# First attention: the pair-exchanged q and k from a permutation product instead of a second projection

## The diff under test

For each of the four groups of q and k, J1 and J now make the plain product alone. VectorE copies bank 7 into an fp32r tile, multiplies bank 7 by the cosines, and takes what the copy lost (bank 7 minus copy) into a second fp32r tile. A new unit X then multiplies both by a 128 x 128 permutation, into bank 7 again, and VectorE goes on as before with the product by the sines, the sum and the split. T0 and T1 now stand each behind a unit of scores of their own, and J1, J and X of one group all behind one unit of scores. `wqk` is half as wide; the permutation is a new small input.

```diff
-    NJ = 8 if windowed else 4
-    weight = {"Z": 0, "S": 4 if windowed else 2, "O": 5, "O1": 5, "H": 2, "T": 2, "J1": 4, "J": 4, "V1": 4, "V": 4}
+    weight = {"Z": 0, "S": 4 if windowed else 2, "O": 5, "O1": 5, "H": 2, "T": 2, "J1": 4, "J": 4, "X": 2, "V1": 4, "V": 4}
     project = [(k, n, 1) for n in range(2) for k in ("V1", "V")] + [("T", 0, 2), ("T", 1, 2)] \
-        + [(k, j, 2) for j in range(NJ) for k in ("J1", "J")]
+        + [(k, j, 2) for j in range(4) for k in ("J1", "J", "X")[:3 if windowed else 2]]
...
                 if project and 4 * r + s >= (4 if windowed and project[0][2] == 2 else 1):
                     others.append(project.pop(0))
+                    if others[-1][0] == "T" and windowed:
+                        break
...
                     elif kind == "J":
                         dve.wait_ge(x_done, x + 1)
-                        if windowed and n % 2 == 0:
-                            dve.tensor_tensor(rows[:, 0, :], psum[:, 7, :], rope[:, 0, :], ALU.mult
-                                              ).then_inc(x_free, 1)
+                        if windowed:
+                            link(dve.tensor_copy(swapped[:, 0, :], psum[:, 7, :]))
+                            dve.tensor_tensor(rows[:, 0, :], psum[:, 7, :], rope[:, 0, :], ALU.mult)
+                            dve.tensor_tensor(swapped[:, 1, :], psum[:, 7, :], swapped[:, 0, :].bitcast(F32),
+                                              ALU.subtract).then_inc(x_free, 1)
+                            dve.wait_ge(x_free, x + 1)
                             return
...
+                    elif kind == "X":
+                        dve.wait_ge(x_done, x + 1)
+                        dve.tensor_tensor(rows[:, 1, :], psum[:, 7, :], rope[:, 1, :], ALU.mult).then_inc(x_free, 1)
+                        dve.wait_ge(x_free, x + 1)
+                        link(dve.tensor_tensor(rows[:, 0, :], rows[:, 0, :], rows[:, 1, :], ALU.add))
...
+                        split(rows[:, 0, :], n, b, done)
...
-                        g, swapped = (n // 2, n % 2) if windowed else (n, 0)
-                        col = (g // KD * (2 if windowed else 1) + swapped) * D + (g % KD) * P
+                        col = n * P
...
+                    elif kind == "X":
+                        bank7_free(x)
+                        for part in range(2):
+                            ins = pe.matmul(bank7, swap[:], swapped[:, part, :], start=(part == 0), stop=(part == 1))
+                        ins.then_inc(x_done, 1)
...
-        "a_qk": by_rows(np.concatenate([wq, wq[:, swap], wk, wk[:, swap]], 1), KD),
+        "a_qk": by_rows(np.concatenate([wq, wk], 1), KD),
```

More of the change, by code:

```diff
@@ L281, in attention @@
     ahead_of_all += maxima
-    BANK7 = "TJVH"
+    BANK7 = "TJXVH"
     x_units = lambda plan: sum(k in BANK7 for k, _, _ in plan)
-    LINKS = {"J": 1, "H": 1}
+    LINKS = {"J": 1, "X": 2, "H": 1}
     links = lambda plan: sum(LINKS.get(k, 0) + 2 * (k == "M" and n % UPT == UPT - 1) for k, n, _ in plan)
@@ L329, in attention @@
             gain = sb("gain", [P, 2, D])
+            swap_in, swap, swapped = sb("swap_in", [P, P]), sb("swap", [P, P], F32R), sb("swapped", [P, 2, SEQ], F32R)
+            loads += [(swap_in[:], w["swap"], weights_in)]
             loads += [(rope[:], w["rope"], weights_in), (gain[:], w["gain"], weights_in),
@@ L367, in attention @@
         chain = pr.sem("chain")
-        NW = 6 if windowed else 3
+        NW = 7 if windowed else 3
         LOADS = 16 * 2 * NPROD * 2
@@ L508, in _ @@
                     dve.wait_ge(weights_in, 16 * NW)
+                    dve.tensor_copy(swap[:], swap_in[:])
                     dve.tensor_copy(window_bf[:], rows[:, 0:2, :]).then_inc(window_ready, 1)
@@ L532, in unit @@
                     elif kind == "J":
-                        g = n // 2 if windowed else n
                         dve.wait_ge(x_done, x + 1)
-                        if windowed and n % 2 == 0:
-                            dve.tensor_tensor(rows[:, 0, :], psum[:, 7, :], rope[:, 0, :], ALU.mult
-                                              ).then_inc(x_free, 1)
+                        if windowed:
[4 more added lines that the diff above has]
+                            dve.wait_ge(x_free, x + 1)
@@ L539, in unit, with done @@
                             return
-                        if windowed:
-                            dve.tensor_tensor(rows[:, 1, :], psum[:, 7, :], rope[:, 1, :], ALU.mult
-                                              ).then_inc(x_free, 1)
+                        def done(ins):
+                            ins.then_inc(x_free, 1)
                             dve.wait_ge(x_free, x + 1)
[L544 to L555, removed]
@@ L557, in unit, with done @@
-                        if not first(it, c):
-                            dve.wait_ge(parts_out[g], b * 16)
-                        split(whole, g, b, done)
+                            dve.sem_inc(parts_ready, 1)
+                        if not first(it, c):
+                            dve.wait_ge(parts_out[n], b * 16)
+                        split(psum[:, 7, :], n, b, done)
+                    elif kind == "X":
[3 more added lines that the diff above has]
+                        link(dve.tensor_tensor(rows[:, 0, :], rows[:, 0, :], rows[:, 1, :], ALU.add))
+                        def done(ins):
+                            ins.then_inc(parts_ready, 1)
+                            dve.wait_ge(parts_ready, b * NPJ + n + 1)
+                        if not first(it, c):
+                            dve.wait_ge(parts_out[n], b * 16)
+                        split(rows[:, 0, :], n, b, done)
@@ L1809, in build @@
         attention(pr, "a_", True, y_res, stats2, stats["stat"],
-                  {"qk": a["a_qk"], "v": a["a_v"], "o": a["a_o"], "rope": a["rope"], "gain": a["ln1"],
+                  {"qk": a["a_qk"], "v": a["a_v"], "o": a["a_o"], "rope": a["rope"], "gain": a["ln1"], "swap": a["swap"],
                    "window": a["window"]}, cst, psum, qk_parts, input_statistics)
@@ L1866, in shape_constants @@
     return {"rope": rope.astype(np.float32), "window": window.astype(np.float32), "count": count.astype(np.float32),
-            "ident": np.eye(P, dtype=np.float32)}
+            "ident": np.eye(P, dtype=np.float32), "swap": np.eye(P, dtype=np.float32)[np.arange(P) ^ 1]}
 def layouts(i):
     i = {k.replace("L0_", ""): np.asarray(v) for k, v in i.items()}
-    swap = np.arange(D) ^ 1
     both = lambda g, b: np.ascontiguousarray(np.broadcast_to(np.stack([g, b])[None], (P, 2, D)))
```

## The program it belongs to

```python
def apply_rope(x, cos, sin):
    xr = x[..., 0::2]
    xi = x[..., 1::2]
    ...
    or_ = xr * c - xi * s
    oi_ = xr * s + xi * c
    return jnp.stack([or_, oi_], axis=-1).reshape(x.shape)

def attention(x, wq, wk, wv, wo):
    q = (x @ wq).reshape(b, s, N_HEADS, HEAD_DIM)
    k = (x @ wk).reshape(b, s, N_HEADS, HEAD_DIM)
    v = (x @ wv).reshape(b, s, N_HEADS, HEAD_DIM)
    q = apply_rope(q, cos, sin)
    k = apply_rope(k, cos, sin)
    mask = (j <= i) & (i - j <= WINDOW_PER_SIDE)
    scores = jnp.einsum('bqhd,bkhd->bhqk', q, k) * scale
    ...
    return out @ wo
```

## The kernel as it stood

| | |
|---|---|
| time, median of 3 runs | 2863.53 us (2839.98 to 2898.04) |
| profiled execution, its own time | 2854.65 us |
| profiled execution, its span | 2852.9 us |
| TensorE matmuls (PE) busy | 2320.9 us, 81% |
| VectorE (DVE) busy | 1528.1 us, 54% |
| ScalarE (ACT) busy | 937.9 us, 33% |
| products of q and k in the first attention (L646) | 256 records, mean 692 ns |

### One profiled run, no edit

One profiled execution on the slowest core, in us unless ns is written; L12 is line 12 of the kernel. 1 busy time (PEld: TensorE's weight loads), 2 busy tenths in 40 slices (PEclk: granted clock), 3 DMA queues, 4 the chain that ended last, 5 costly groups with the idle time before them and its releaser, 6 DMA issues. The chain is left out here.

```text
span 2852.9 us, 35859 instructions
## 1 busy us (share of the span) xinstructions
PE 2320.9 (81%) x11872; PEld 1478.0 (52%) x11872; DVE 1528.1 (54%) x3206; ACT 937.9 (33%) x1256; POOL 665.0 (23%) x602
## 2 busy tenths in 40 slices
PE   0788999989878884799995478888889933599997
PEld 0234444445557673688884133333333333488886
DVE  7444555545355554455553567777676434455553
ACT  0012222223421110355552014454444711355543
POOL 2011000110024332344552200000000026354543
PEclk9879999999988997899997659999997965799999
DMA  4534442243032101234324533332332051243422
GB/s 133 96 60 69 76 73 53 50 61 66 2 135 45 45 27 28 79 74 104 69 27 92 103 50 75 76 69 57 75 67 31 2 150 30 58 104 69 104 30 27
DMA packets 132644, 188.31 MB, mean 66 GB/s; under 512 B 36846, under 2 KB 82318, under 8 KB 128272
## 3 DMA queue, kind: packets, MB, share of 16 engines
q1 hardware_dynamic: 101776, 156.45, 24.2%
q0 software_dynamic: 30720, 29.99, 7.1%
HBM read 120.50 MB, written 69.60 MB: 67 GB/s over the span
## 5 line engine op out<-in xcount | busy, mean ns | idle before, releaser
L571 DVE TENSOR_REDUCE b_row_max<-banks 128x1 f32<-128x512 f32 x512 | 334.6, 687 | 123.9 <-PE banks L683 110.5
L492 ACT ACTIVATE b_probs<-banks 128x1024 f32<-128x1024 f32 x256 | 254.4, 1025 | 297.3 <-PE banks L719 296.0
L568 DVE TENSOR_REDUCE a_row_max<-banks 128x2 f32<-128x512 f32 (+1 forms) x256 | 157.6, 623 | 236.9 <-PE banks L677 232.7
L492 ACT ACTIVATE a_probs<-banks 128x1024 f32<-128x1024 f32 x128 | 130.1, 1024 | 360.7 <-PE banks L712 360.6
L683 PE MATMUL banks<-b_k_stack,b_q_stack 48*128 48x512 f32 x512 | 224.7, 543 | 26.8 <-DVE b_row_max L571 26.5
L683 PEld LDWEIGHTS banks<-b_k_stack,b_q_stack 48*128 48x128 f32 x512 | 86.7, 201 | 248.7 <-DVE b_row_max L571 220.8
L1299 PE MATMUL banks<-n_rowsT,n_fc_parts 128*128 128x512 f32 x768 | 182.8, 394 | 2.1 <-DVE n_rowsT L1199 2.1
L1299 PE MATMUL banks<-m_rowsT,m_fc_parts 128*128 128x512 f32 x768 | 182.3, 393 | 2.1 <-DVE m_rowsT L1199 2.1
L646 PE MATMUL banks<-a_zT,a_wqk 128*128 128x512 f32 x256 | 152.9, 692 | 31.7 <-DVE a_rows L537 20.3
L1314 PE MATMUL banks<-n_hid_parts,n_fc_parts 128*128 128x512 f32 x768 | 178.3, 391 | 0.0
L1314 PE MATMUL banks<-m_hid_parts,m_fc_parts 128*128 128x512 f32 x768 | 178.2, 391 | 0.0
(11 more groups left out here) (234 smaller groups left out, 4003.0 us busy)
## 6 DMA issues: line engine op xcount, KB each, us to landing
qk_parts<-a_parts SPq DMA_DIRECT2D x32, 512.0 KB, 2.8
m_fc<-in_fc SPq DMA_DIRECT2D x16, 1024.0 KB, 7.6
qk_parts<-b_parts SPq DMA_DIRECT2D x32, 512.0 KB, 2.8
n_fc<-in_fc SPq DMA_DIRECT2D x16, 1024.0 KB, 7.2
a_q_stack<-qk_parts SPq DMA_DIRECT2D x96, 128.0 KB, 5.6
a_k_stack<-qk_parts SPq DMA_DIRECT2D x96, 128.0 KB, 8.5
b_q_stack<-qk_parts SPq DMA_DIRECT2D x96, 128.0 KB, 4.4
b_k_stack<-qk_parts SPq DMA_DIRECT2D x96, 128.0 KB, 7.0
```

Of the source, the lines that this page charges most:

```text
L492: act.activation(probs[:, r % 2, s, :], psum[:, 2 + 2 * (n % 2):4 + 2 * (n % 2), :].rearrange("p a c -> p (a c)"), ACT.Exp, scale=SCALE).t ...
L568: ins = dve.tensor_reduce(row_max[:, i, h:h + 3:2], scores, AX.X, ALU.max)
L571: ins = dve.tensor_reduce(row_max[:, i, h:h + 1], psum[:, k % 2, :], AX.X, ALU.max)
```

## On the chip

Change in run time: +1.9%.

The changed kernel took 2903.33 us (median of 4 runs, 2894.05 to 2911.26) beside 2854.66 us for the kernel before (with a fourth run; 2863.53 us was the median of three). The ratio is 1.0191, 95% interval 1.0144 to 1.0239: slower, clear of the noise, though whether by more than 2% stays open. Ratios here are of fast runs alone (a slow run of the kernel before, 2898.04 us, is left out), so they differ a little from those of the medians. By the interval 41 to 68 us are lost where 6 us were to be won. The profiled execution took 2911.26 us. Its page answers to the table of before with these lines; the two digit rows, in tenths, are in 40 slices of the span.

The account below looks back on a forecast made before the run. TensorE's own time and holes in the first attention, at full clock, were taken as the bound. -5.9 + 6.7 - 1.8, about -1 us a step, -6 us over six steps, made 2857 us; 8 in 10 between 2822 and 2887.

Parts of the forecast that it names:

- TensorE sets the pace, at the full clock: First attention: in an 80 us stretch, about one step, TensorE is busy 72.04 us at full granted clock, VectorE 41.27 us.
- TensorE's work falls by 5.9 us a step: First attention: eight of sixteen J1/J units removed, 7.7 us a step; four X units added, about 1.8 us.
- X starts 3.24 us after J: Inside each group: VectorE begins 1.17 us after J began, then needs three operations of about 0.69 us before X.
- A wait of 1.7 us stays open for each X, 6.7 us a step: Between J and X: a hole of 2.28 us, into which the plan puts 0.8 of an M unit at 0.74 us each.
- The old waits for bank 7, 1.8 us a step, go: First attention: TensorE's old holes of this kind, 5.2 + 3.9 us over five steps, disappear.
- About -1 us a step in sum: First attention: -5.9 + 6.7 - 1.8 us a step, giving -6 us over the six steps that project.
- The sequences ahead of the loop are unchanged: Two sequences ahead of the loop, where little fills either chain, counted as unchanged: no gain or loss.
- The rival: First attention: no M fills the hole, bank 7 wait about 1.3 us a group; +6.4 us a step, eight times; no separate chance.

## Afterwards

### Why the prediction was wrong

The main cause of the measured outcome: in the changed first attention TensorE runs for much of the time at 1.2 instead of 2.4 GHz. Over 200 to 600 us the granted clock was 0.99 before and 0.78 after, and the first attention ended 67.8 us later (849.9 against 782.1 us). With six useless products put into each wait of TensorE before X in the loop, and nothing taken out, the clock was 0.99, the first attention ended at 762.6 us and the kernel took 2836.6 us instead of 2903.3 us. X started 3.23 us after J in both, so the gain did not come from a shorter chain. It is not a matter of one execution either: over the whole kernel the granted clock was 0.868 to 0.871 in all four runs of the changed kernel, and 0.888 to 0.906 in the ten with the waits filled.

Point by point:

- *TensorE sets the pace, at the full clock.* The first half held (busy 353.4 of 400 us, VectorE 196.8). The second was read from the trace before (clock 1.00) and carried into the kernel after as if it were a constant. This is the step that failed: every term of the sum was priced at full clock, the clock of the changed kernel was 0.78, and the same half product costs 0.96 us at full clock and 1.86 us at half clock (398.55 to 400.41 us).
- *TensorE's work falls by 5.9 us a step.* About right at full clock: X held the engine for 0.57 us (372.95 to 373.52 us in the run with the waits filled) where 0.45 us was assumed (the row read gives 0.43), which makes 5.4 us.
- *X starts 3.24 us after J.* Measured 3.23 us.
- *A wait of 1.7 us stays open for each X, 6.7 us a step.* Measured 1.45 us, 5.8 us a step.
- *The old waits for bank 7, 1.8 us a step, go.* They did.
- *About -1 us a step in sum.* From the first J1 of the loop to the first J1 of its sixth step, a step took 83.8 us before, 97.0 us in the changed kernel and 80.6 us with the waits filled and the clock at 0.99. So the sum had the right sign at full clock, with -3.2 us a step; some 1.2 us of that is half clock in the kernel before (82.6 us over its first four steps), and where the rest comes from no run shows. With the clock as it fell, the step was 13.2 us longer.
- *The sequences ahead of the loop are unchanged.* Nearly: the first product with `wo`, behind the first step of the loop, started 5.2 us later (266.8 against 261.6 us).
- *The rival, that VectorE delays the maxima, no M fills the wait and TensorE also waits after X for bank 7, 2915 us.* It names a time close to the measured one for another reason. A unit of maxima stood in the wait (3.23 us less 0.96 us of J and 1.46 us idle leave 0.81 us for it), and J1 behind X did not wait for bank 7 between 200 and 720 us.

What lets the clock fall, and what keeps it down, is narrowed, not settled. In the trace of the changed kernel it stood at 1.00 up to 394 us, was 0.62 in the 2 us in which the wait of 1.46 us ended, and then 0.50; it was back at 1.00 from 402 to 404 us and fell again behind the next wait. The kernel before, with its own wait lengthened to the same sum (33.2 us), kept a mean of 0.95; it makes twice as many fp32 products. The changed kernel with more work and the waits left open had 0.93 (useless bf16 products ahead of J1) and 0.88 (fp32 products put back).

It is less the number of falls than the time that the clock then stays down that sets the changed kernel apart. Read in rows of 2 us from 200 to 720 us, the clock fell 3 times in the kernel before and 3 times with the waits filled. With waits left open it fell 12 times in the changed kernel, 10 times in the kernel before with its wait lengthened, and 15 times each with the useless products ahead of J1 and with the fp32 products put back. It stayed down for 30 us or more four times in the changed kernel (some 31, 37, 37 and 82 us) and once in each of the other three (some 31, 34 and 37 us); the other stretches at half clock in these four kernels were of some 10 us at most. So the long stretches were fewer both with as many fp32 products as before the change and with useless products elsewhere in the step, in one trace of each. Lighter work without any wait was not run, and what brings the clock back, no run here separates.

Short waits between groups of matmuls are named for this in the Trainium skill, "TensorE: Matmul & The Clock Gate", section "A second HAM failure mode: psum-queue depth-cycling": where TensorE idles briefly and often, its clock swings between its two levels, and throughput suffers from the change back and forth. The trace agrees, with the clock at 1.00 before 394 us, 0.50 from 396 to 400 us, 1.00 from 402 to 404 us, 0.52 from 404 to 436 us and 1.00 again up to 440 us, in one step of the loop.

### What to carry to other kernels

A granted clock of 1.00 in the profile belongs to that order of work; a change that takes work off TensorE and puts a short wait in its place has to be priced at both levels of the clock. Before such a change is dropped, look at the clock row by stage, and fill the wait: with useful work if the plan has some whose own waits don't move elsewhere (X moved behind the next unit of scores left waits of 16.2 us at J1, a clock of 0.92 and the time of the kernel before, 2853.9 us), or, as a test that takes one run, with useless products, which here gave 67 us back.

A wait alone does not tell its price. In the kernel before the change, with two more operations of VectorE before it gives bank 7 back, once for each group of q or k, the waits for that bank in the first attention grew by 37.9 us (20.3 to 58.2 us), the stage ended 52.6 us later (834.7 against 782.1 us), and the clock kept 0.95. In the changed kernel waits of the same sum went with a clock of 0.78.

### What was not expected of the hardware

TensorE stayed at half clock while it was nearly always at work: in the changed kernel from 404 to 436 us it was busy for 28.14 of 32 us at a mean clock of 0.52, and only then came back to 1.00. From 408 to 416 us it was busy for all of the 8 us at 0.50. Two further waits, of 0.96 and 2.11 us, lie later in the long stretch, so it is not the price of one wait alone; but the loss lies on the work behind the waits, at half clock, more than in the waits. In the kernel with the useless products ahead of J1 a wait of 1.46 us before X ended at 391.83 us; the clock had a mean of 0.57 from 394 to 398 us and was 1.00 from 398 to 420 us, although three more such waits (1.46, 1.46 and 2.11 us) ended in these 22 us.

More work made the kernel faster: with useless products in the waits, 120 of them between 200 and 600 us, TensorE finished 2647 matmul records there instead of 2075.
